# A GRU and a coupled ODE on one core: set-up reordered, small inputs in one transfer, GRU one part of a step later at the start

## The diff under test

- cond, x of two steps (it was four), the biases and the ODE bias are one array `small`, packed by the host, in one transfer on ScalarE's queue. SyncE's queue begins with W_ih; x of steps 2 and 3 comes after the coupling.
- The bias rows lie as 128 x 128 (pieces of 128 on the partitions) instead of 4 rows of 768, and are picked by a selection tile of 128 x 256 that GpSimd makes with `affine_select`. Their low part is made on VectorE.
- The low part of both coupling halves is made on VectorE; the second stands between `rh` and `npre` of GRU step 0. (Before, GpSimd made the second half's.)
- The coupling products of the very first stage start their accumulation themselves and come right behind the products of h of GRU step 0. What the first seed held is added on VectorE (`point1`, `point2`, `point3`), and `q1` comes directly from `nzb`.
- Shares of p0 and q0 are made on ScalarE ahead of the W_hh splits; `x_and_bias(0)` comes behind them.
- In `body(1)` and `body(2)` (LATE = 2) the GRU's parts lie one stage or more later than before; `body(2)` holds the products of h for GRU steps 1 and 2. From `body(3)` on the order is that of before.
- Some waits of VectorE that another wait implies are left out (in `cube`, before `tanh_rest(0)` and in `add_drive`).

```diff
@@ SyncE
-            sp.dma_start(cond[:, :], cond_in).then_inc(ld_state, 16)
-            sp.dma_start(x[:, 0 : XFIRST * W], x_in[:, 0:XFIRST, :].rearrange("p t w -> p (t w)")).then_inc(ld_x0, 16)
-
-            sp.wait_ge(brow_zero, 1)
-            sp.dma_start(brow[0:P:32, :], biases_in).then_inc(ld_b, 16)
-            sp.dma_start(wih[:, 0, :], wih_in[:, 0, :]).then_inc(ld_wih[0], 16)
-            sp.dma_start(fbias[:, :], fbias_in).then_inc(ld_fb, 16)
-            sp.dma_start(wih[:, 1, :], wih_in[:, 1, :]).then_inc(ld_wih[1], 16)
+            for k in range(2):
+                sp.dma_start(wih[:, k, :], wih_in[:, k, :]).then_inc(ld_wih[k], 16)
             for k in range(2):
                 sp.dma_start(whh[:, k, :], whh_in[:, k, :]).then_inc(ld_whh[k], 16)
             sp.dma_start(coup[:, :, :], coup_in).then_inc(ld_coup, 16)
-            sp.dma_start(x[:, XFIRST * W :], x_in[:, XFIRST:, :].rearrange("p t w -> p (t w)")).then_inc(ld_x, 16)
+            sp.dma_start(x[:, XFIRST * W : 4 * W], x_in[:, XFIRST:4, :].rearrange("p t w -> p (t w)")).then_inc(ld_x1, 16)
+            sp.dma_start(x[:, 4 * W :], x_in[:, 4:, :].rearrange("p t w -> p (t w)")).then_inc(ld_x, 16)
@@ GpSimd
+            for a in range(4):
+                quarter = picks[a * B : (a + 1) * B, :].rearrange("p (r b) -> p r b", b=B)
+                pool.affine_select(quarter, quarter, pattern=[[-1, 8], [0, B]], base=0, channel_multiplier=1,
+                                   compare_op=ALU.is_equal, fill=0.0).then_inc(picked, 1)
@@ TensorE, behind the products of h of GRU step 0
+            pe.wait_ge(lo_coup, 2)
+            pe.wait_ge(t2_ready[0], 1)
+            coupling_hi(ps_first, start=True)
+            coupling_lo(ps_first).then_inc(c_ready[0], 1)
+
             pe.wait_ge(g0_tr, 1)
-            x_part(ps_r, r_cols, 1, pick_both)
+            x_part(ps_r, r_cols, 1)
...
@@ TensorE, body
+                    if not (first and s == 0):
+                        pe.wait_ge(t_ready[s], i)
+                        pe.wait_ge(seed_ready[s], i - 1 if s == 0 else i)
+                        coupling_hi(ps_c[s])
+                        pe.wait_ge(t2_ready[s], i)
+                        coupling_lo(ps_c[s]).then_inc(c_ready[s], 1)
                     if first:
+                        if s == 1:
+                            reset_and_candidate_of_h(g0_h1, g0_h2, 1)
+                            update_of_h()
+                        if s == 2:
+                            reset_of_x(i)
+                            update_of_x(i)
+                        if s == 3:
+                            candidate_of_x(i)
+                    elif i == LATE:
                         if s == 0:
+                            reset_and_candidate_of_h(h1_ready, h2_ready, i - 1)
                         if s == 1:
+                            update_of_h()
+                            reset_of_x(i)
                         if s == 2:
+                            candidate_of_x(i)
+                            update_of_x(i)
                         if s == 3:
+                            reset_and_candidate_of_h(h1_ready, h2_ready, i)
+                            update_of_h()
@@ ScalarE, set-up
+            act.dma_start(small[:, :], small_in).then_inc(ld_small, 16)
...
+            act.wait_ge(g0_p0, 1)
+            for s in (2, 3):
+                share_of_p0(s)
+            for s in (2, 3):
+                share_of_q0(s, 1)
+            recovery_kept()
             for k, cols in whh_pieces:
                 act.wait_ge(ld_whh[k], 16)
                 affine(whh1[:, k, cols], whh[:, k, cols], WSCALE).then_inc(hi_whh, 1)
+            act.wait_ge(fbw_ready, 1)
+            x_and_bias(0)
             act.wait_ge(ld_coup, 16)
-            affine(cp1[:, :, :], coup[:, :, :], WSCALE).then_inc(hi_coup, 1)
-
+            affine(cp1[:, 0, :], coup[:, 0, :], WSCALE).then_inc(hi_coup, 1)
             act.wait_ge(g0_r, 1)
             act.activation(tr[:, :], ps_r[:, 0:W], ACT.Tanh, scale=0.5 / WSCALE).then_inc(g0_tr, 1)
+            affine(cp1[:, 1, :], coup[:, 1, :], WSCALE).then_inc(hi_coup, 1)
@@ VectorE, set-up (stt(out, a, c, b) is a * c + b)
+            stt(seed1_p[:, :], p0[:, :], BASE_OF_P0[1], seed1_q[:, :]).then_inc(seed1_p_ready, 1)
...
+            stt(point1[:, :], p0[:, :], -STEP[0] / WSCALE * BASE_OF_P0[0], cub[:, :]).then_inc(point1_ready, 1)
...
+            dve.wait_ge(hi_coup, 1)
+            stt(cp2[:, 0, :], coup[:, 0, :], WSCALE, cp1[:, 0, :], op1=ALU.subtract).then_inc(lo_coup, 1)
             dve.wait_ge(g0_tr, 1)
             dve.wait_ge(g0_hn, 1)
             stt(rh[:, :], tr[:, :], 1.0, ps_h[:, 0:W], ALU.add, ALU.mult).then_inc(g0_rh, 1)
+            dve.wait_ge(hi_coup, 2)
+            stt(cp2[:, 1, :], coup[:, 1, :], WSCALE, cp1[:, 1, :], op1=ALU.subtract).then_inc(lo_coup, 1)
             dve.wait_ge(g0_rh, 1)
             stt(npre[:, :], rh[:, :], 0.5, ps_i[:, 0:W]).then_inc(g0_npre, 1)
-            dve.wait_ge(hi_coup, 1)
-            stt(cp2[:, 0, :], coup[:, 0, :], WSCALE, cp1[:, 0, :], op1=ALU.subtract).then_inc(lo_coup, 1)
...
+            stt(point2[:, :], ps_first[:, 0:W], STEP[0] / WSCALE, point1[:, :], op1=ALU.subtract).then_inc(point2_ready, 1)
...
+            stt(point3[:, :], xbzh[:, :], STEP[0] / WSCALE, point2[:, :]).then_inc(point3_ready, 1)
...
             dve.wait_ge(g0_nzb, 1)
-            dve.wait_ge(g0_xbzh, 1)
+            stt(q1, nzb[:, :], -STEP[0], point3[:, :]).then_inc(q_ready[1], 1)
```

More of the change, by code:

```diff
@@ L10 @@
 WSCALE = 256.0
-XFIRST = 4
+XFIRST = 2
 DT = 0.01
@@ L66, in sem @@
             return ctx.enter_context(nc.semaphore(name))
+        small = sb("small", [P, W + XFIRST * W + P + HALVES])
+        cond, x_first = small[:, 0:W], small[:, W : W + XFIRST * W]
+        brow, fbias = small[:, 3 * W : 3 * W + P], small[:, 3 * W + P :]
         x = sb("x", [P, T * W])
@@ L120, in build @@
             sem("g0_" + k) for k in ("r", "tr", "hn", "z", "tz", "zs", "rh", "npre", "n", "zh"))
-        g0_xbzh, g0_nzb, g0_h, g0_h1, g0_h2, g0_q, g0_p0, g0_p0_part = (
-            sem("g0_" + k) for k in ("xbzh", "nzb", "h", "h1", "h2", "q", "p0", "p0_part"))
-        brow_scaled, coup_scaled, fbw_ready, ps_c_open = sem("brow_scaled"), sem("coup_scaled"), sem("fbw_ready"), sem("ps_c_open")
+        g0_xbzh, g0_nzb, g0_h, g0_h1, g0_h2, g0_p0, g0_base = (
+            sem("g0_" + k) for k in ("xbzh", "nzb", "h", "h1", "h2", "p0", "base"))
+        point1_ready, point2_ready, point3_ready, seed1_q_ready, seed1_p_ready, seed1_x_ready = (
+            sem(k) for k in ("point1_ready", "point2_ready", "point3_ready", "seed1_q_ready", "seed1_p_ready", "seed1_x_ready"))
+        fbw_ready, ps_other_open = sem("fbw_ready"), sem("ps_other_open")
         rh_ready, zpre_ready, tr_ready, tz_ready, z_ready, m_ready, npre_ready, n_ready = (
@@ L196, in _ @@
         def _(pool):
[L197 to L204, removed]
@@ L220, in _ @@
+            pool.wait_ge(picked, 4)
+            for s in (2, 3):
+                pool.wait_ge(sp0_ready[s], 1)
+                pool.wait_ge(sq0_ready[s], 1)
+                pool.tensor_tensor(base_d[s][:, :], sp0[s][:, :], sq0[s][:, :], ALU.add).then_inc(base_d_ready[s], 1)
+            pool.wait_ge(xhi_ready, 1)
+            pool.tensor_tensor(x_pair(1, 1), two(x, 1).rearrange("p (t w) -> p t w", t=2), x_pair(1, 0),
+                               ALU.subtract).then_inc(xlo_ready, 1)
             pool.wait_ge(g0_h1, 1)
@@ L239, in state_rest, with half_outputs @@
                 pool.tensor_tensor(h2[:, :], h_of(i), h1[:, :], ALU.subtract).then_inc(h2_ready, 1)
+            def half_outputs(c):
+                xc = x_first if c == 0 else two(x, c)
+                pool.wait_ge(h_ready, 2 * c + 1)
+                pool.tensor_tensor(two(outb, c), xc, two(hist_h, c), ALU.add).then_inc(y_ready, 1)
             def body(i, last_gru=False, last=False):
                 first = i == 1
[L244 to L258, removed]
-                if not first:
+                if i == LATE:
+                    state_rest(i - 1)
+                if not first:
+                    pool.wait_ge(t2_ready[0], i)
+                    base_with_drive(2, i)
+                    base_with_drive(3, i)
+                    base_with_q0(2, i)
+                    pool.wait_ge(t2_ready[1], i)
+                    if not (i == LATE or last):
+                        kept_share(i)
+                    base_with_q0(3, i)
+                    if i == LATE:
+                        half_outputs(0)
+                    pool.wait_ge(t2_ready[2], i)
+                    if i == LATE:
+                        kept_share(i)
+                    elif not (last_gru or last):
+                        state_rest(i)
                     pool.wait_ge(y_ready, i // 2)
@@ L266, in body @@
                 if first:
+                    kept_share(i)
+                elif i == LATE:
                     state_rest(i)
[L268 to L272, removed]
```

(175 more changed lines are left out.)

208 lines of the change are left out of this document (101 added, 107 removed).

## The computation

```python
def cell(h, x):                      # GRU
    gi = x @ W_ih + b_ih
    gh = h @ W_hh + b_hh
    i_r, i_z, i_n = jnp.split(gi, 3, axis=-1)
    h_r, h_z, h_n = jnp.split(gh, 3, axis=-1)
    r = sigmoid(i_r + h_r); z = sigmoid(i_z + h_z)
    n = jnp.tanh(i_n + r * h_n)
    return (1.0 - z) * n + z * h
x = x + GRU(cond_2048, x)            # layer 0

def _derivative(q, p, drive, coupling, bias):
    dq = q - q**3 / 3.0 - p + drive + jnp.tanh(q) @ coupling.T + bias
    dp = EPSILON * (q + ALPHA - BETA * p)
    return dq, dp
# per time step: four stages of _derivative, q and p clipped to +-20
x = x + ODE(q0=cond_2048, p0=cond_2048, drive=x)   # layer 1
```

## Baseline

| | before |
|---|---|
| device time, median of 3 | 167.02 us (166.9 to 167.15) |
| the profiled execution | 167.21 us, span 165.4 us |
| VectorE busy | 152.4 us (92%), 940 instructions |
| TensorE busy (matmul) | 136.5 us (83%), 4100 |
| ScalarE busy | 113.4 us (69%), 631 |
| GpSimd busy | 85.4 us (52%), 267 |
| chain that ended last | TensorE 52%, VectorE 23%, ScalarE 11%, issue 7%, DMA 3%, SyncE's queue 2% |
| mean granted TensorE clock | 0.682 of full |

### Profiler output for the unedited kernel

The page is one execution under the profiler, slowest core; times in us unless marked ns, Lnnn a source line. Parts: engine busy times, 40 slices in busy tenths (PEclk is TensorE's granted clock), DMA queues, the critical chain, the costliest instruction groups (busy, mean ns, idle before and its releaser), DMA issues.

```text
span 165.4 us, 10891 instructions
## 1 busy us (share of the span) xinstructions
PE 136.5 (83%) x4100; PEld 124.4 (75%) x4100; DVE 152.4 (92%) x940; ACT 113.4 (69%) x631; POOL 85.4 (52%) x267
## 2 busy tenths in 40 slices
PE   0068999989989989989988998999999998999642
PEld 0067888878878888888887888988888887888531
DVE  1778899999999999999999999999999999999973
ACT  5765667777676766777777767686777767676640
POOL 4834356555545556555564555656465555555430
PEclk9999975585895675595585567558586569655555
DMA  3880000000000000000000000000000000000000
GB/s 76 289 341 6 6 6 15 11 6 20 4 18 6 20 4 7 21 4 22 6 20 2 20 4 20 8 4 22 6 20 4 16 6 20 6 8 20 4 16 18
DMA packets 5724, 4.67 MB, mean 28 GB/s; under 512 B 4772, under 2 KB 4900, under 8 KB 5672
## 3 DMA queue, kind: packets, MB, share of 16 engines
q1 hardware_dynamic: 5672, 3.98, 8.0%
HBM read 2.93 MB, written 1.05 MB: 24 GB/s over the span
## 4 chain that ended last, share of the span: by engine, by line
PE 52%; DVE 23%; ACT 11%; issue 7%; DMA 3%; SPq 2%; DVEq 0%
PE ps_c_first L285 17%; PE ps_c_other L285 14%; ACT t L439 8%; PE ps_r L285 6%; DVE ps_q_odd L575 5%; PE ps_i L285 5%; PE ps_z L285 4%; DMA whh<-whh_dram 3%; DVE ps_c_other L575 3%; PE ps_h L285 3%; DVE ps_q_even L575 3%; ACT sp L429 3%; DVE cub L575 2%; DVE ps_c_first L575 2%; DVE p L734 2%
## 5 line engine op out<-in xcount | busy, mean ns | idle before, releaser
L285 PE MATMUL ps_c_first<-t,cp 128*128 128x32 bf16 (+1 forms) x768 | 35.1, 187 | 12.3 <-ACT t L439 10.3
L285 PEld LDWEIGHTS ps_c_first<-t,cp 128*128 128x128 f16 x768 | 28.2, 104 | 18.7 <-ACT t L439 14.7
L285 PE MATMUL ps_c_other<-t,cp 128*128 128x32 bf16 (+1 forms) x768 | 35.0, 188 | 4.4 <-ACT t L439 2.6
L285 PEld LDWEIGHTS ps_c_other<-t,cp 128*128 128x128 f16 x768 | 28.3, 104 | 9.4 <-ACT t L439 5.7
L226 POOL TENSOR_TENSOR base_d<-sp,drive 128x64 f32<-128x64 f32 x64 | 19.1, 319 | 24.1 <-DVE t L579 24.1
L579 DVE TENSOR_TENSOR t<-t 128x64 f16<-128x64 f32 x128 | 28.8, 225 | 2.7 <-ACT t L439 0.7
L439 ACT ACTIVATE t<-ps_q_odd 128x64 f32<-128x64 f32 x64 | 14.3, 223 | 15.6 <-DVE ps_q_odd L575 13.4
L429 ACT ACTIVATE sp<-p 128x64 f32<-128x64 f32 x64 | 15.7, 247 | 10.3 <-DVE p L734 10.3
L285 PE MATMUL ps_r<-xhl,wih 128*128 128x32 f16 x384 | 15.2, 183 | 8.6 <-DVE wih L575 8.5
L285 PE MATMUL ps_r<-h,whh 128*128 128x32 f16 x384 | 20.3, 187 | 0.9 <-DVE whh L575 0.9
L231 POOL TENSOR_TENSOR base_q<-sq,base_d 128x64 f32<-128x64 f32 x64 | 20.5, 321 | 1.0 <-ACT sq L429 0.6
(11 more groups left out here) (100 smaller groups left out, 403.0 us busy)
## 6 DMA issues: line engine op xcount, KB each, us to landing
out_dram<-outb SPq DMA_DIRECT2D x15, 64.0 KB, 1.6
x<-x_dram SPq DMA_DIRECT2D x1, 896.0 KB, 8.0
wih<-wih_dram SPq DMA_DIRECT2D x2, 384.0 KB, 3.4
whh<-whh_dram SPq DMA_DIRECT2D x2, 384.0 KB, 5.8
coup<-coup_dram SPq DMA_DIRECT2D x1, 256.0 KB, 6.3
x<-x_dram SPq DMA_DIRECT2D x1, 128.0 KB, 2.3
out_dram<-outb SPq DMA_DIRECT2D x2, 32.0 KB, 1.5
cond<-cond_dram SPq DMA_DIRECT2D x1, 32.0 KB, 1.8
```

Of the source, the lines that this page charges most:

```text
L285: return pe.matmul(ps[:, half * B : (half + 1) * B], w[:, k, tile * P : (tile + 1) * P], mov, start=start, stop=True, skip_group_check=True)
```

## A guess before measuring

Weight arrival and a serial chain of small operations were taken as the bound. Transfer -1.5, split +0.4, direct q1 -1.2, 0 to -0.2 behind it: about -2.4 us, giving 164.6 us, range 163.2 to 165.8.

## On the chip

The kernel now needs 1.4% less time.

| | before | after |
|---|---|---|
| device time, median of 4 | 167.05 us (166.9 to 167.15) | 164.71 us (164.34 to 164.87) |
| ratio | | 0.9858, 95% interval 0.984 to 0.9876 |
| span of the profiled execution | 165.4 us | 163.0 us |
| VectorE busy | 152.4 us, 940 | 151.6 us, 944 |
| mean granted TensorE clock | 0.682 | 0.688 |

A forecast was written before the change was run, and what follows sets the result against it.

The forecast's parts named there:

- perhaps a shade: Loop from the third step on: order as before, 4.63 us step stays or shortens slightly through VectorE's dropped waits; 0 to -0.2 us behind q1.
- The transfers: Set-up: weights issued first, 1.6 us earlier, land about 1.5 us earlier, ScalarE and VectorE follow; -1.5 us.
- The second coupling split between rh and npre of GRU step 0: Added to the chain on VectorE, about as long as the existing split, 0.42 us; +0.4 us in the sum.
- nzb, the new share of GRU step 0 from which q1 is made: End of GRU step 0: comes some 1.1 us earlier than 13.67, near 12.5 us.
- The direct q1: First ODE step: q1 one operation after nzb, about 12.8; second coupling at 13.3 to 13.6, not 15.68; -1.2 us.
- The catch-up: Second ODE step holds two products of h, 5.4 us against 4.6; lighter rest of first step cancels it within some tenths.
- The strongest rival of the forecast: Catch-up stalls every stage, loop settles 0.1 us worse per step, 3 us come back, ending at 167.7 us; slower given 0.04.

## Looking back

### Why the time was forecast rightly, and four of its terms were not

The forecast was 164.6 us (163.2 to 165.8), and 164.71 us was measured. That the number came out is luck: errors of opposite sign met in the sum, and the main cause of the gain was not among its large terms. Below, the lead of an event is the time by which it comes earlier than in the kernel before.

**The main cause: fewer waits in the loop, five of VectorE and two of GpSimd per step.** Dropping them was forecast at "perhaps a shade", 0 to 0.2 us for everything behind the second coupling. With these waits put back in the changed kernel it took 166.69 us, against 165.19 us for the changed kernel with its small inputs on another queue, a move that changed nothing. With the waits dropped alone in the old kernel it took 165.54 us against 167.35 us, ratio 0.9891 (0.9865 to 0.9918). So in these two pairs 1.5 to 1.8 us of the 2.3 us are theirs. Each was a second wait on an operation that has one already (the square's semaphore implies that its point is there), and looked free. The traces show two costs. An ordinary step is 4.55 us instead of 4.57, in four traces against four, 0.5 us over 28 steps. And the instruction stream is longer: with the waits put back the changed kernel has 10881 instructions, without them 10691. VectorE pauses for up to 0.32 us now and then with "issue" as the only reason, and about 0.7 us behind the pause a packet of 8 KB goes over the instruction queue 14. The packets of that queue that go with VectorE's pauses recur every 14.2 us with the waits and every 15.8 us without. That fits VectorE's stream, which has 42 instructions in an ordinary step with the waits (29 operations and 13 separate waits) and 37 without: 42/37 = 1.135, and 15.8/14.2 = 1.11. Long steps cost 1.7 us before and 0.8 us after.

Part of that is luck of position. From step 5 to step 32, nine packets of this series pass before and eight after, but seven of the nine fall in a long step and only four of the eight. Moving VectorE's stream by 32 instructions left the changed kernel at ratio 0.9848, but made the old kernel 1.0 us faster (0.9941), 0.45 us of it seen in the loop's trace. So shifted, the two kernels are 1.5 us apart; with some 0.6 us for set-up and first steps (the ratio of 0.9962 with the waits put back), about 0.9 us are left there for the waits. A pause costs only when it falls where the chain runs through VectorE, which is argued from the steps that a packet passed without any cost (82.5 us in the kernel after), not shown by a run of its own. That the pause is a wait for instructions is likewise read from its place beside the packet. Whether VectorE's five waits or GpSimd's two matter was not tried apart.

The Trainium skill ("Runtime: NRT & Kernel Launch", section "Instruction fetch mechanics") says that an engine's instructions are refilled in blocks of 16 KiB while it executes, and that this is mostly hidden behind the rate of issue. The packets of queue 8 agree with the size (0.52 MB in 32 packets). Those of queue 14 are 8 KB (0.15 MB in 18), and pauses of up to 0.32 us stand next to them, so they are not hidden here; the measurement decides.

**The transfers: forecast 1.5 us, seen 1.2 us at the first product with W_hh, worth 0.8 us alone.** The forecast took it that W_hh (5.59 us of waiting on the chain) would land earlier by what the issue of the weights moved forward, and the splits would follow. The weights did land earlier than that, W_hh's second half at 7.8 us against 10.3. But they stopped being the bound: the small inputs, now issued at the same moment as the first weights, landed at 4.93 us where the state had been there at 2.54 us, and the splits ran behind them without a gap. With the transfers alone in the old kernel it took 166.65 us, ratio 0.9952 (0.9934 to 0.9971). Moving the small inputs of the changed kernel to the front of the weights' queue brought them at 3.14 us and changed nothing in the time (ratio 0.9857), as the weights then bound again.

**The second coupling split between rh and npre of GRU step 0: forecast 0.4 us, seen 0.3 us.** The lead fell from 1.21 us at rh to 0.92 us at npre.

**nzb, the new share of GRU step 0 from which q1 is made: forecast at 12.5 us, came at 13.08.** A term was overlooked. In the program of VectorE point2, xbzh, point3 and seed1_x now stand ahead of nzb; the first of them waits for the first coupling (12.42 us), while the candidate n was ready at 12.25 us. The lead fell by 0.3 us from npre to nzb.

**The direct q1: forecast 1.2 us, seen 1.1 us.** The lead went from 0.59 us at nzb to 1.69 us at the second coupling. The mechanism was as forecast; the second coupling itself came at 13.99 us where 13.3 to 13.6 was forecast, as nzb was late.

**The catch-up: forecast to cancel, cost 0.85 us.** The second ODE step, which holds two products of h, was forecast at 5.4 us and took 5.2 (18.57 to 23.77) against 4.6 before. The rest of the first step was forecast to get lighter in return, and failed to: from the second coupling to step 2 it took 4.58 us, against 4.30 before. The timeline of the kernel after:

```profile
17.24 0.23 DVE L711 TENSOR_TENSOR hist_h<-zh,nzb 128x64 f32<-128x64 f32 x1
...
17.81 0.22 DVE L623 SCALAR_TENSOR_TENSOR drive<-hist_h,xbw 128x64 f32<-128x64 f32 x1
...
18.20 0.22 DVE L623 SCALAR_TENSOR_TENSOR ps_c_first<-p,drive 128x64 f32<-128x64 f32 x1
...
18.57 0.45 PE L295 MATMUL ps_c_first<-t,cp 128*128 128x32 bf16 x12 [1.25 <-DVE ps_c_first L623]
```

The ODE had caught up with the GRU: TensorE stood 1.25 us idle until the state of GRU step 1, its drive and the seed were made. An ODE that starts earlier does not make the GRU earlier, whose step 1 became the bound. So of the 1.1 us of the direct q1 little is left at step 4, where all that came with it is worth about 0.3 us: with the waits put back in the changed kernel the clip (the write of q) of step 4 came at 28.03 us, with the transfers alone in the old one at 28.37 us.

Terms as measured in the two traces, in us: -1.2 transfers, +0.3 split, +0.3 order on VectorE, -1.1 direct q1, +0.7 catch-up (0.85 up to step 3, 0.13 of it won back in the next), -1.4 loop (0.5 the ordinary steps, 0.9 the long ones); together -2.4, the difference of the spans.

The strongest rival of the forecast, a loop that settles into a pace 0.1 us worse per step, did not come: the loop kept its order and became faster.

### What to carry to other kernels

- In a loop of small operations, count the separate waits of the busiest engine: a second wait that the first one implies is an instruction, it lengthens the stream, and here seven of them per step cost between 0.9 and 1.8 us of 167 us, by where the pauses fell. The instruction count in the first line of the page shows them, the operation counts do not.
- When a chain is shortened at its head, follow the lead event by event to the loop before adding it up. A second chain that it must meet (here the GRU's state) takes the lead back where they join.
- A total that comes out as forecast proves none of its terms; the distance between equal events, step by step, tells which part holds the gain.

### What the runs showed of the hardware that was not expected

- 64 waits on VectorE became 32 instructions (10723 against 10691), so two waits share one. In the loop, five second waits on five operations of VectorE are five instructions a step; GpSimd's two are one, as one of its operations keeps a separate wait in either case. In the old kernel, the 32 and the end of their run held the first operation until 4.02 us, where it had started at 2.54 us, and yet the kernel was faster.
- Pauses of up to 0.32 us in VectorE with no releaser stand about 0.7 us ahead of packets of the instruction queue, and moved by about 4 us with them when 32 instructions were put ahead of the loop.
- The granted TensorE clock hardly shows in the time of a step. Two stretches of the kernel after, about one ordinary step each (busy time of TensorE, its weight loads, VectorE, ScalarE and GpSimd, then the granted clock, third from the end):

```profile
105.80:110.30 4.50, 4.11 (x128) 3.72 (x128) 4.46 (x31) 3.46 (x21) 2.53 (x8) 1.00 0.04 10
137.90:142.50 4.60, 4.29 (x129) 3.96 (x128) 4.55 (x31) 3.27 (x21) 2.48 (x8) 0.50 0.07 15
```

  At 2.4 GHz the step (22) took 4.52 us, at 1.2 GHz the step (29) 4.55 us. Twice the clock took 0.03 us off this one step, while TensorE was busy for 4.11 us in place of 4.29.
